# Masks of a graph-attention layer moved from TensorE to VectorE, with a new order of ScalarE's and VectorE's work

**Profiler page.** One profiled execution on the slowest core, in us unless ns is written; L12 is line 12 of the kernel. 1 busy time (PEld: TensorE's weight loads), 2 busy tenths in 40 slices (PEclk: granted clock), 3 DMA queues, 4 the chain that ended last, 5 costly groups with the idle time before them and its releaser, 6 DMA issues.

```text
span 1131.4 us, 27162 instructions
## 1 busy us (share of the span) xinstructions
PE 1092.0 (97%) x9686; PEld 1017.3 (90%) x9718; DVE 908.7 (80%) x2738; ACT 888.3 (79%) x2734; POOL 383.5 (34%) x496
## 2 busy tenths in 40 slices
PE   9889999999999999999999999999999999999874
PEld 8879999999999999999999999999999999999864
DVE  4568888888888888888888888888888888888764
ACT  5557887788888778788877878887888887787664
POOL 1333233433333343323334332333423233432421
PEclk8999999999999999999999999999999999999988
DMA  8000010001000000000000000000000000000000
GB/s 275 27 20 11 20 30 29 2 29 30 28 28 28 26 2 28 28 28 28 28 13 15 28 28 28 28 28 4 24 28 28 28 28 28 0 19 20 10 11 29
DMA packets 27875, 32.35 MB, mean 29 GB/s; under 512 B 2694, under 2 KB 23434, under 8 KB 27578
## 3 DMA queue, kind: packets, MB, share of 16 engines
q1 hardware_dynamic: 27184, 31.47, 8.9%
q10 hardware_dynamic: 650, 0.34, 0.1%
HBM read 23.41 MB, written 8.39 MB: 28 GB/s over the span
## 4 chain that ended last, share of the span: by engine, by line
PE 93%; DVE 4%; ACT 2%; issue 1%; DMA 0%; POOL 0%; ACTq 0%; POOLq 0%; DVEq 0%
PE b L401 25%; PE d L392 16%; PE b L408 12%; PE d L613 11%; PE d L587 5%; PE b L392 4%; PE b L696 3%; PE d L463 3%; PE b L675 3%; PE b L572 2%; PE b L431 2%; PE b L628 1%; PE b L434 1%; PE b L523 1%; PE b L429 1%
## 5 line engine op out<-in xcount | busy, mean ns | idle before, releaser
L767 ACT ACTIVATE qk_p<-d,qk_max 128x128 f32<-128x128 f32 x512 | 179.2, 412 | 2.5 <-DVE qk_max L1030 2.5
L933 POOL TENSOR_TENSOR h_res<-h_res,b_r 128x256 f32<-128x256 f32 x64 | 46.7, 750 | 303.9 <-ACT h_res L758 303.9
L910 POOL TENSOR_TENSOR vare<-mv,eps 128x2 f32<-128x2 f32 x96 | 62.2, 648 | 249.4 <-DVE mv L993 249.4
L777 ACT ACTIVATE wh<-d 128x1024 f32<-128x1024 f32 x64 | 65.6, 1025 | 87.7 <-PE d L392 87.7
L1030 DVE CUSTOM_DVE_ANT_0 d<-d,mask 128x128 f32<-128x128 f32 x512 | 130.2, 325 | 2.0 <-issue 2.0
L958 POOL TENSOR_TENSOR gat_gp_low<-gat_g,gat_gp_high 128x1024 fp32r<-128x1024 f32 x32 | 76.2, 2383 | 159.5 <-ACT gat_gp_high L857 159.5
L613 PE MATMUL d<-add_pt,wh 128*128 128x128 f32 x1024 | 128.0, 278 | 2.0 <-ACT wh L777 2.0
L767 ACT ACTIVATION_READ_ACCUMULATOR qk_p<-d,qk_max 128x1 f32 x512 | 129.2, 252 | 0.0
L401 PE MATMUL b<-wo_w_high,gat_gp_high 128*128 128x258 f32 x512 | 125.8, 283 | 2.6 <-DVE add_p L1005 1.3
L613 PEld LDWEIGHTS d<-add_pt,wh 128*128 128x128 f32 x1024 | 119.2, 192 | 9.1 <-issue 8.3
L401 PE MATMUL b<-wo_w_low,gat_gp_high 128*128 128x258 f32 x512 | 125.7, 282 | 0.0
(11 more groups left out here) (186 smaller groups left out, 3454.5 us busy)
## 6 DMA issues: line engine op xcount, KB each, us to landing
x_in<-in_xT SPq DMA_DIRECT2D x32, 256.0 KB, 3.1
x_res<-in_x SPq DMA_DIRECT2D x32, 256.0 KB, 3.2
out_x<-out_s SPq DMA_DIRECT2D x32, 256.0 KB, 2.2
gat_g<-in_W_headsT SPq DMA_DIRECT2D x1, 1024.0 KB, 5.2
wh<-in_W_heads SPq DMA_DIRECT2D x2, 512.0 KB, 8.9
qk_p<-in_W_outT SPq DMA_DIRECT2D x1, 1024.0 KB, 11.0
shared<-in_W_out SPq DMA_DIRECT2D x1, 1024.0 KB, 13.3
qk_pt<-in_w SPq DMA_DIRECT2D x2, 256.0 KB, 8.8
```

Source lines behind the costliest of these rows:

```text
L767: a = act.activation(qk_p[:, r, ob, b, :], at(f"qk_scores_{half}")[:, j * P:(j + 1) * P], ACT.Exp, bias=mx[:, j:j + 1], scale=-1.0, accum_ ...
```

**Timings so far.**

- median of 3 runs: 1135.74 us (1133.77 to 1135.83)
- the profiled execution: 1133.36 us, span 1131.4 us
- mean granted clock of TensorE: 0.988
- TensorE busy: 1092.0 us (97%)
- VectorE (DVE) busy: 908.7 us (80%)
- ScalarE (ACT) busy: 888.3 us (79%)
- GpSimd (POOL) busy: 383.5 us (34%)
- chain that ended last: PE 93%, DVE 4%, ACT 2%, issue 1%

**Reference program.**

```python
# layer 0: x1 = layernorm(x + gnn(x, adj))
Wh = einsum('bnf,hfo->bhno', x, W)                       # 4 heads, 256 -> 256
e = f1[:, :, :, None] + f2[:, :, None, :]                # f1, f2: Wh times the halves of a
e = where(e > 0, e, 0.01 * e)
attn = softmax(where(adj > 0, e, NEG_INF))
h = elu(einsum('bhnm,bhmo->bhno', attn, Wh))             # -> [b, n, 1024]
out = elu(the same with W_out, a_out: one head, 1024 -> 256)
ffn = maximum(out @ w1 + b1, 0.0) @ w2 + b2
gnn = layernorm(ffn + out) * ln_gamma + ln_beta
# layer 1: x2 = layernorm(x1 + mha(x1, adj))
q, k, v = heads of x1 @ W.T + b                          # 8 heads of 32
attn = softmax(where(adj == 0, -inf, q @ k.T / sqrt(32)))
mha = (attn @ v) @ Wo.T + bo
```

**Modification.** The mask no longer goes into PSUM by a matmul of the mask with the identity, neither for the two add-score tiles nor for `add2_scores`. The DVE adds it instead, block by block (`tensor_tensor_reduce`, which adds the mask, changes the sign and takes the row's extreme at the same time), in place of a `tensor_reduce` over all blocks, and the exponentials take `scale=-1.0`. For the add branch this comes behind the attention blocks and `gat_low_1`, and its exponentials and its normalisation come last of their kind. ACT makes the high part of gat2, and the DVE the low part, in the following turn instead of at the end of the same one. The DVE makes both halves of the masked attention scores before the low part of `hid`, and signals each half after its first four blocks and after all eight; ACT makes the first four exponentials of half 0 ahead of the evictions of `ffn1`. On PE both wh products come ahead of the transposes of `add_p`. `h_t`, `x1_t`, `p_t_1` and the start's `out_scores` change their PSUM tiles.

```diff
--- before.py
+++ after.py
@@ -68,12 +68,12 @@
 PRODUCTS = [
     ("add_scores_0", "b6", "A", "leaky_0"), ("add_scores_1", "b5", "A", "leaky_1"),
     ("proj", "b7", "E", "y2_ready"), ("qk_scores_0", "d0", "C", "qk_exp_0"), ("qk_scores_1", "d1", "C", "qk_exp_1"),
-    ("ffn1", "b4", "D", "hid_high"), ("wh2_0", "b5", "B", "wh2_ready_0"), ("h_t", "b7", "D", "h_t_ready"),
+    ("ffn1", "b4", "D", "hid_high"), ("wh2_0", "b5", "B", "wh2_ready_0"), ("h_t", "b6", "D", "h_t_ready"),
     ("ffn2", "b4", "D", "y_ready"), ("wh2_1", "b7", "B", "wh2_ready_1"), ("wh_0", "d0", "A", "wh_ready_0"),
-    ("wh_1", "d1", "A", "wh_ready_1"), ("p_t_0", "b5", "A", "p_t_ready_0"), ("p_t_1", "b6", "A", "p_t_ready_1"),
+    ("wh_1", "d1", "A", "wh_ready_1"), ("p_t_0", "b5", "A", "p_t_ready_0"), ("p_t_1", "b4", "A", "p_t_ready_1"),
     ("qk_probs_t_0", "d0", "C", "qk_pt_ready_0"), ("v", "b6", "C", "v_ready"),
     ("f2_t", "b4", "B", "f2_t_ready"), ("gat_0", "d1", "A", "gat_ready_0"),
-    ("x1_t", "b7", "D", "x1_t_low"), ("add2_scores", "b4", "B", "add2_sum_f"), ("qk_probs_t_1", "d0", "C", "qk_pt_ready_1"),
+    ("x1_t", "b6", "D", "x1_t_low"), ("add2_scores", "b4", "B", "add2_sum_f"), ("qk_probs_t_1", "d0", "C", "qk_pt_ready_1"),
     ("f_t", "b5", "X", "f_t_low"), ("q", "b7", "D", "q_ready"), ("mha_t", "b6", "C", "mha_t_low"),
     ("gat_1", "d0", "A", "gat_ready_1"), ("p2_t", "b4", "B", "p2_t_ready"), ("k", "b5", "D", "k_ready"),
     ("gat2", "b4", "B", "gat2_ready"),
@@ -204,7 +204,7 @@
         qk_p = sb("qk_p", [P, RT, OB, G, P])
         qk_max = sb("qk_max", [P, RT, OB * G])
         qk_pt = sb("qk_pt", [P, RT, OB, G, P])
-        gap = sb("gap", [P, 2])
+        gap = sb("gap", [P, 5])
         qk_sum = sb("qk_sum", [P, RT, OB * G])
         qk_rec = sb("qk_rec", [P, RT, OB * G])
         mha_t = parts("mha_t", [P, KC, G, P])
@@ -268,7 +268,7 @@
                         "gat2_exp gat2_high slope_0 slope_1 add2_sum_f gat_exp_0 gat_exp_1 q_ready k_ready "
                         "mha_t_high v_ready gat_high_0 out_ready h_t_ready")
 
-        dve_done = sems("x_t_low hid_low f_t_low qk_max_0 qk_max_1 y_ready y_stats y_mv "
+        dve_done = sems("x_t_low hid_low f_t_low qk_max_0 qk_max_1 qk_max_first_0 qk_max_first_1 y_ready y_stats y_mv "
                         "leaky_0 leaky_1 add_max_0 add_max_1 y_scaled y_added y1_stats y1_mv wh2_ready_0 "
                         "wh2_ready_1 f2_high f2_low add_rec_ready add_norm x1_ready f2_t_ready "
                         "leaky2 add2_max_ready add2_rec_ready add2_norm x1_t_low "
@@ -426,10 +426,9 @@
                         pe.wait_ge(*read(f"add_scores_{hp}", it))
                         ps = at(f"add_scores_{hp}")
                         by_graph = ps[:].rearrange("p (h b m) -> p b h m", h=2, b=G)
-                        pe.matmul(ps[:], ident_b[:], mask4[:].rearrange("p a n -> p (a n)"), start=True, stop=True)
                         for b in range(G):
                             pe.matmul(by_graph[:, b], f_t[:, b, :], pick_r[:, 2 * hp:2 * hp + 2, :],
-                                      start=False, stop=False, skip_group_check=True)
+                                      start=(b == 0), stop=False, skip_group_check=True)
                         for h in range(2):
                             mm = pe.matmul(ps[:, h * G * P:(h + 1) * G * P], pick_r[:, HA + 2 * hp + h, :],
                                            f_t[:].rearrange("p b n -> p (b n)"), start=False, stop=True,
@@ -548,7 +547,7 @@
                 def out_scores(ks):
                     for k in ks:
                         for oc in range(KC):
-                            mm = pe.matmul(bank["b4"][:, 2 * k:2 * k + 2], stage_wot[:, oc, k * P:(k + 1) * P],
+                            mm = pe.matmul(bank["b6"][:, 2 * k:2 * k + 2], stage_wot[:, oc, k * P:(k + 1) * P],
                                            ao_cols[:, oc], start=(oc == 0), stop=(oc == KC - 1))
                     return mm
 
@@ -559,7 +558,7 @@
                     pe.wait_ge(prepared["b1_ready"], 1)
                 if A:
                     wh_product(0)
-                if it.first(1):
+                if A:
                     wh_product(1)
                 if A:
                     pe.wait_ge(dve_done["add_norm"], n_a)
@@ -574,8 +573,6 @@
                 if it.first(1):
                     pe.wait_ge(prepared["out_t_landed"], 16 * 2)
                     out_scores(range(K1 // 2))
-                elif A:
-                    wh_product(1)
 
                 def qk_probs_transposed(half):
                     pe.wait_ge(*read(f"qk_probs_t_{half}", it))
@@ -631,10 +628,8 @@
                     pe.wait_ge(*read("add2_scores", it))
                     ps = at("add2_scores")
                     pe.wait_ge(dve_done["f2_t_ready"], n_b)
-                    pe.matmul(ps[:, 0:G * P], ident_b[:], mask4[:, 0:G, :].rearrange("p a n -> p (a n)"),
-                              start=True, stop=True)
                     pe.matmul(ps[:, 0:G * P], pick2_r[:, 1, :], f2_t[:].rearrange("p b n -> p (b n)"),
-                              start=False, stop=True, skip_group_check=True).then_inc(pe_done["add2_scores_done"], 1)
+                              start=True, stop=True).then_inc(pe_done["add2_scores_done"], 1)
                 if C:
                     qk_probs_transposed(1)
                 if X:
@@ -716,11 +711,18 @@
                 n_x, n_a, n_b, n_d, n_c, n_o = [g[stage].plus(1).value() for stage in "XABDCO"]
                 if it.first(3):
                     act.wait_ge(prepared["b1_ready"], 1)
-                if A:
-                    for hp in range(HA // 2):
-                        act.wait_ge(pe_done[f"add_scores_done_{hp}"], n_a)
-                        act.activation(flat(add_p[:, 2 * hp:2 * hp + 2], "h b m"), at(f"add_scores_{hp}")[:], ACT.Copy,
-                                       scale=SLOPE).then_inc(act_done[f"slope_{hp}"], 1)
+                def slope(hp):
+                    act.wait_ge(pe_done[f"add_scores_done_{hp}"], n_a)
+                    act.activation(flat(add_p[:, 2 * hp:2 * hp + 2], "h b m"), at(f"add_scores_{hp}")[:], ACT.Copy,
+                                   scale=SLOPE).then_inc(act_done[f"slope_{hp}"], 1)
+
+                if A:
+                    slope(0)
+                if D:
+                    act.wait_ge(dve_done["gat2_ready"], n_d)
+                    act.activation(gat2_gp[0][:], gat2_g, ACT.Copy).then_inc(act_done["gat2_high"], 1)
+                if A:
+                    slope(1)
                 if O:
                     par = g["O"].base % 2
                     act.wait_ge(pool_done["shift2_ready"], n_o)
@@ -736,11 +738,23 @@
                     act.wait_ge(dve_done[f"add_max_{hp}"], n_a)
                     for j in range(hp * HA // 2 * G, (hp + 1) * HA // 2 * G):
                         t = add_p[:, j // G, j % G, :]
-                        a = act.activation(t, t, ACT.Exp, bias=add_max[:, j:j + 1], accum_out=add_sum[:, j:j + 1])
+                        a = act.activation(t, t, ACT.Exp, bias=add_max[:, j:j + 1], scale=-1.0,
+                                           accum_out=add_sum[:, j:j + 1])
                     a.then_inc(act_done[f"add_exp_{hp}"], 1)
 
-                if A:
-                    add_exp(0)
+                def qk_exp(half, rows):
+                    act.wait_ge(dve_done[f"qk_max_first_{half}" if rows == 0 else f"qk_max_{half}"], n_c)
+                    mx = flat(qk_max[:, 2 * half:2 * half + 2], "r j")
+                    sums = flat(qk_sum[:, 2 * half:2 * half + 2], "r j")
+                    for j in range(rows * OB * G, (rows + 1) * OB * G):
+                        r, ob, b = 2 * half + rows, j // G % OB, j % G
+                        a = act.activation(qk_p[:, r, ob, b, :], at(f"qk_scores_{half}")[:, j * P:(j + 1) * P], ACT.Exp,
+                                           bias=mx[:, j:j + 1], scale=-1.0, accum_out=sums[:, j:j + 1])
+                    if rows == 1:
+                        a.then_inc(act_done[f"qk_exp_{half}"], 1)
+
+                if C:
+                    qk_exp(0, 0)
                 if D:
                     act.wait_ge(pe_done["ffn1_done"], n_d)
                     for fc in range(KC):
@@ -751,26 +765,18 @@
                         a = act.activation(hid_p[0][:, fc].rearrange("p b n -> p (b n)"), at("ffn1")[:, fc * F:(fc + 1) * F],
                                            ACT.Relu, bias=b1_c[:, fc:fc + 1])
                     a.then_inc(act_done["hid_high"], 1)
-                if A:
-                    add_exp(1)
+                if C:
+                    qk_exp(0, 1)
                 if D:
                     act.wait_ge(pe_done["h_t_done"], n_d)
                     act.activation(h_res[:].rearrange("p b n -> p (b n)"), at("h_t")[:], ACT.Copy)\
                         .then_inc(act_done["h_t_ready"], 1)
-
-                def qk_exp(half):
```

(119 more changed lines are left out.)

**After the run.** Change in run time: -0.22%.

The changed kernel took 1132.52 us in the median of 20 runs (1130.07 to 1135.93), the kernel before 1135.7 us in 20 runs beside them (1133.46 to 1136.61). The ratio is 0.9978 with a 95% interval of 0.9971 to 0.9986: faster by 0.2%, some 3 us, where 1119 us was forecast. The profiled execution is one of the slower ones, 1134.94 us, span 1133.0 us at a mean granted clock of 0.982, so its span is no measure of the change; the length of a turn is.

The account below looks back on a forecast made before the run. The prediction took TensorE to bound the steady state: 1135.7 us before, less 18.2 for the mask matmuls, plus 1.5 for the last turns, gave 1119 us, range 1113 to 1129.

Parts of the forecast that it names:

- the price of what TensorE gave up: Three mask matmuls leave each TensorE turn: 0.23 us per 512-column one, 0.11 for the 256-column one, 18.2 us over 32 turns.
- nothing of the gain should be lost inside a turn: VectorE and ScalarE were to deliver in time inside the turns, so TensorE's full 0.57 us a turn would be kept.
- TensorE bounds the steady state: TensorE busy 1092.0 of 1131.4 us, waits some 30 us nearly all at the ends; columns removed should shorten all 32 turns.
- The DVE's bill: VectorE: ten more masked blocks at 0.244 us, 2.44 us, less reduces of 0.69, 0.69 and 0.42: 0.64 us more a turn.
- the tightest dates: x1 for its transpose, slack 1.4 us falling to some 0.7, and hid's low part for the second feed-forward product.
- The third matmul: The 256-column mask matmul on TensorE, counted as a saving of 0.11 us in each turn.
- The ends: Last turns, where TensorE waits anyway: hid_low comes behind all 16 attention blocks, 1 to 2 us taken back.

**Why the prediction was wrong.**

**Outcome.** The forecast was 1119 us, the kernel took 1132.5. The direction and the price of what TensorE gave up were right; the step that failed was "nothing of the gain should be lost inside a turn", where 0.42 us of the 0.56 were lost. The sum had the masked blocks on the DVE at 0.244 us each and put nothing down for GpSimd. The main cause: the masked add blocks that went to the DVE read two operands from SBUF and stood still while GpSimd added a bias to h_res; with that add cut to two columns the changed kernel took 1123.3 us and its turn went from 33.06 to 32.77 us, while the same cut in the kernel before changed nothing (ratio 1.0004). A second, smaller loss in the same row of DVE work comes from the change's last step; the two overlap, as told below.

**TensorE's saving.** Three mask matmuls at 0.23, 0.23 and 0.11 us, 0.57 us a turn (0.56 as measured over the turns), was the right price: the stretch with the first two became 0.42 us shorter in the changed kernel, and 0.46 us with the matmuls simply left out. But a matmul's price is a saving only as far as the next engine leaves room. With the three matmuls left out of the kernel before and nothing put in their place, the time was 1134.6 us (ratio 0.9995), the turn 33.13 us instead of the 32.64 us that the price promised. "TensorE bounds the steady state" was read from its 97% and from a list of waits with nothing inside a turn; both were true, and yet the turn could give only 0.07 us. Of the 0.49 us that did not come, about 0.26 stood ahead of h_t, 0.11 ahead of mha_t, and the rest in two other stretches whose cause was not traced.

**The next limit in the old order.** It ran from gat2 through ScalarE and the DVE to the add that frees the PSUM tile of the projection for h_t, and ended 0.26 us ahead of h_t's first matmul; with the matmuls out it was 0.06. The change itself removes it, by moving h_t to another tile and the reduces out of that row. So nearly all of the gain needs the new order and the new tiles as well: without the masks' matmuls the turn was 33.13 us in the old order and 32.75 in the new one (there with reduces in place of the add branch's blocks). Order and tiles were not tried apart. The prediction did not see this and credited the removal alone.

**The DVE's bill.** The prediction charged ten blocks at 0.244 us, the pitch of blocks that read PSUM, and came to 0.64 us net a turn. Blocks in SBUF are a little cheaper when free, 0.21 us apart, and the total was right: with GpSimd's add cut down VectorE was busy for 929.0 us against 908.7 before, 0.63 us a turn. What was not in the sum is 1.08 us for two blocks at 0.75 us, one behind each of GpSimd's two adds. With it the low part of f2 (f2_low) was ready 0.15 us ahead of its transposes on TensorE (f2_t) instead of 1.43, and TensorE waited 0.25 us in each turn, 8 us in 32 turns. The prediction looked at x1 and at the low part of hid as the tightest dates; the date that broke first was f2_low, 1.5 us before x1 in the DVE's list. x1 was as late, 0.15 us ahead of its transpose where some 0.7 had been forecast (0.94 with GpSimd's add cut down), but as TensorE had already waited at f2_t the transpose of x1 lost only 0.02 us. The sizes fit: with GpSimd's add cut down f2_low had 0.96 us, 0.81 more than the 0.15 at which TensorE waits; 1.08 less 0.81 is 0.27, the 0.25 and 0.02 us lost.

**Why a DVE instruction stands still.** With reduces in place of the blocks and all of GpSimd's work kept, the pair of reduces took 1.27 us, undisturbed, and the turn was 32.75 us. One SBUF input passes, two do not. The Trainium skill, page "SBUF — State Buffer", states this rule: a DVE instruction with two SBUF inputs contends with a GpSimd instruction that reads SBUF (section "Who interferes with whom"), and the one that issues second stands until the first has finished (section "Summary: rules for kernel authors"). The traces agree: 0.75 us a block, 0.54 us more than a free one, beside GpSimd adds of about 0.75 us. In the kernel before, the same GpSimd add lay beside blocks that read PSUM, and they kept their 0.25 us from start to start.

**The last step of the change.** The prediction put nothing down for ScalarE's first four exponentials ahead of the eviction of ffn1, and I took them as harmless, as ScalarE stood idle for 0.92 us ahead of them. They are not: the high part of hid comes later and the DVE, now behind all 16 attention blocks, starts its low part only when that ends. With this step alone undone the turn was 32.87 us and the time 1130.1 us (ratio 0.995, interval 0.993 to 0.9969), against 33.06 us and 0.9978 (0.9971 to 0.9986) with it. The prediction named hid's low part as a tight date for TensorE; what it cost was 0.19 us of the DVE's row of work, not a wait of TensorE on it. This loss and the collision lie in one row and do not add up. With the step undone and the collision still there, 0.27 less 0.19 should leave 0.08 us of waiting ahead of f2_t and x1_t, and 0.07 were measured. With the collision gone f2_low had 0.81 us to spare although the step was still in, so the step alone should cost nothing; this is worked out from the two runs, both at once were not tried.

**The third matmul.** Its 0.11 us was not given back: the piece from x1's transpose to mha_t stayed at 3.71 us, with the matmul and without. ScalarE's row (high part of x1_t, add2 sum, exponential of gat_0, copy of the probabilities) held it in both kernels; in both, mha_t started about 0.1 us behind the end of the copy, although the list of waits before shows nothing there. With GpSimd's add cut down the piece was 3.68 us; with the copy then moved ahead of the exponential as well it was 3.43 us, but gat2 waited 0.6 us a turn for ScalarE, and the time rose from 1123.3 to 1132.0 us.

**The ends.** 1 to 2 us were set aside for the last turns. 0.14 us in some 29 steady turns is 4 us, and the medians differ by 3.2, so about 1 us went there, an estimate (by the interval of the ratio, a gain of 1.6 to 3.3 us, it is 0.7 to 2.4). The order of size was right. Which wait took it was not tried.

**The sum again.** 33.20 less 0.56 is 32.64 us. Added back: 0.25 in front of f2_t, 0.11 in front of mha_t, 0.06 elsewhere, 33.06 us. 0.42 us in 32 turns is 13.4 us, close to the 13.5 us between 1119 and 1132.5. What stays open is the 0.06 us, and how near to the 32.77 us of the kernel with GpSimd's add cut down a kernel that computes everything can come; the best of that kind here was the one with the last step undone, at 32.87 us.

**What to carry to other kernels.**

In a kernel whose limiting engine is 97% busy and never waits, measure how far ahead of it each producer finishes, at every hand-over and also at every release of a buffer: these margins, and not the price of the removed work alone, bound what a removal can bring. Before work moves to the DVE, look up for each instruction whether both inputs lie in SBUF and what GpSimd does at that time; place such instructions beside idle GpSimd time, or let one input come from PSUM, as the blocks of the kernel before did. A filler in front of an eviction is free only if nobody downstream starts the moment that eviction ends.

**What the runs showed of the hardware.**

- A masked 128x128 block on the DVE took 0.21 us from start to start with data and mask in SBUF, 0.25 us with the data in PSUM, and 0.75 us where both were in SBUF and GpSimd's 256-column add ran beside it. GpSimd's two adds held exactly two short DVE instructions, one each; the third ran free.
- The waiting goes both ways: two GpSimd adds of two columns each took 0.76 us together when issued while a DVE subtraction of two SBUF inputs ran, and 0.36 us in the kernel before, where they started close to its end.
- The same collision met a second instruction that the change only shifted: the DVE's leaky step of the output head, whose two inputs are the same SBUF tile, had a median of 415 ns before and 860 ns after, where it ran beside GpSimd's add that makes x1b. The line of the changed kernel:

```profile
L1177 DVE SCALAR_TENSOR_TENSOR add_p<-add_z x32: 415/860/866, 54.2 to 1069.9; 128x256 f32<-128x256 f32 x32
```

With GpSimd's add of b2 cut down the turn's phases shift and its median is 417 ns again. What these 0.44 us cost by themselves was not tried; the stretch of TensorE that holds the products behind this step, from mha_t to the attention scores, took 6.67 us with the longer step and 6.68 us without it.
